# Expert tiles of 256 rows with stationary weights, and down products one tile later

**Profiler page.** The page is one execution under the profiler, slowest core; times in us unless marked ns, Lnnn a source line. Parts: engine busy times, 40 slices in busy tenths (PEclk is TensorE's granted clock), DMA queues, the critical chain, the costliest instruction groups (busy, mean ns, idle before and its releaser), DMA issues. The chain is left out here.

```text
span 1588.0 us, 42685 instructions
## 1 busy us (share of the span) xinstructions
PE 1366.6 (86%) x13344; PEld 1063.3 (67%) x13345; DVE 1180.9 (74%) x3082; ACT 885.0 (56%) x1918; POOL 868.0 (55%) x1279
## 2 busy tenths in 40 slices
PE   1499999999999999999999999962599999999950
PEld 1266777767777776777777676641588888888850
DVE  4567888888888888788888887866666666666647
ACT  1166777777777777777777777652133333333310
POOL 2045577677767767676776776663233333333334
PEclk9999999999999999999999999985799999999985
DMA  6433443444344354444434533300211111111139
GB/s 213 123 100 83 129 118 94 118 118 114 103 126 121 92 133 110 103 110 118 122 88 120 128 98 90 87 24 14 59 48 43 46 43 42 46 43 45 42 94 295
DMA packets 176591, 152.61 MB, mean 96 GB/s; under 512 B 21491, under 2 KB 159097, under 8 KB 176036
## 3 DMA queue, kind: packets, MB, share of 16 engines
q1 hardware_dynamic: 159096, 123.07, 30.1%
q0 software_dynamic: 8448, 16.93, 3.3%
q10 hardware_dynamic: 8880, 10.49, 1.9%
HBM read 89.37 MB, written 61.55 MB: 95 GB/s over the span
## 5 line engine op out<-in xcount | busy, mean ns | idle before, releaser
L988 ACT ACTIVATE probs<-p_exp 128x512 f32<-128x512 f32 x768 | 446.5, 603 | 183.6 <-PE p_exp L812 164.3
L1402 POOL TENSOR_SCALAR_AFFINE_SELECT probs<-probs 128x256 f32<-128x256 f32 (+1 forms) x768 | 365.4, 485 | 286.4 <-ACT probs L988 278.3
L1166 DVE TENSOR_REDUCE mx<-p_max 128x2 f32<-128x512 f32 x512 | 351.4, 687 | 169.9 <-PE p_max L786 168.9
L647 POOL DMA_INDIRECT pair_out<-on,v x136 | 133.6, 982 | 284.7 <-ACT on L557 279.3
L784 PE MATMUL p_max<-kt,qt 96*128 96x256 bf16 x1024 | 198.6, 275 | 40.5 <-DMA kt<-k_parts 19.7
L835 PE MATMUL p_out<-probs,v 128*32 128x256 f32 (+1 forms) x4096 | 221.0, 333 | 14.0 <-POOL probs L1402 7.5
L812 PE MATMUL p_exp<-qt,kt 100*128 100x256 bf16 x1024 | 196.7, 273 | 16.8 <-DMA qt<-max_parts 14.0
L621 DVE TENSOR_TENSOR ot<-ot,p_max 128x512 f32<-128x512 f32 x136 | 93.5, 688 | 125.8 <-PE p_max L508 106.5
L1169 DVE TENSOR_REDUCE mx<-p_max 128x4 f32<-128x512 f32 x256 | 173.2, 676 | 2.1 <-PE p_max L795 2.0
L835 PEld LDWEIGHTS p_out<-probs,v 128*32 128x32 f32 x4096 | 112.4, 109 | 85.4 <-POOL probs L1402 24.4
L1449 POOL DMA_INDIRECT rows_sorted<-h,idx x128 | 137.4, 1074 | 50.7 <-ACT probs L988 28.6
(11 more groups left out here) (169 smaller groups left out, 2757.9 us busy)
## 6 DMA issues: line engine op xcount, KB each, us to landing
qt<-q_parts SPq DMA_DIRECT2D x64, 384.0 KB
q_parts<-part_h SPq DMA_DIRECT2D x96, 128.0 KB, 2.0
kt<-k_parts SPq DMA_DIRECT2D x128, 96.0 KB
v<-rows_sorted SPq DMA_DIRECT2D x136, 65.0 KB, 1.8
q_parts<-part_m SPq DMA_DIRECT2D x64, 128.0 KB, 2.0
kt<-k_parts SPq DMA_DIRECT2D x128, 64.0 KB
qt<-pair_out SPq DMA_DIRECT2D x32, 256.0 KB, 5.4
mods<-mod_rows SPq DMA_DIRECT2D x32, 192.0 KB
```

Of the source, the lines that this page charges most:

```text
L647: nc.gpsimd.indirect_dma_start(pair_out, bass.IndirectOffsetOnAxis(rows_in[:, j.slot, DIM:DIM + 1].bitcast(U32), 0), rows_out[:, j.slot, : ...
L988: nc.scalar.activation(probs[:, g % 2, k, :], p_exp[:, k, :], ACT.Exp, scale=SCALE).then_inc(exp_done.sem, 1)
L1166: m = V.reduce_max(mx[:, w, 1, :, h8:h8 + 1].rearrange("p t o -> p (t o)"), p_max[:, bank, :].rearrange("p (t k) -> p t k", t=2), AX.X, ne ...
L1402: G.affine_select(out=blocks, in_=blocks, compare_op=ALU.is_ge, fill=zero, base=0, pattern=[[0, 2 if k < 2 else 4], [1, P]], channel_multi ...
```

**Timings so far.**

- time, median of 3 runs: 1588.82 us (1579.2 to 2478.22)
- time of the profiled execution: 1589.78 us
- its span in the profile: 1588.0 us
- TensorE busy: 1366.6 us (86%)
- VectorE, ScalarE, GpSimd busy: 1180.9, 885.0, 868.0 us
- first expert product, last down product (chain): 1128.84 us, 1528.16 us
- expert tiles: 136 of 128 rows

**Task.**

```
h = layernorm(x) * (1 + cb) + sb                 # 8192 tokens x 128
logits = h @ router_w.T + router_b               # 8 experts
topv, topi = top_k(logits, 2); gates = softmax(topv)
for e in range(8):
    w = sum(gates * (topi == e))
    hid = silu(h @ gate_w[e].T) * (h @ up_w[e].T)   # 128 -> 512
    acc += w * (hid @ down_w[e].T)                  # 512 -> 128
x = x + gb * acc
```

**Patch.** The tiles have 256 rows, 72 of them, in a ring of 6 places. In the gate and up products the roles are swapped: a 128x128 block of weights is stationary and 256 rows move, so that the result has the hidden features on the partitions and is used as the stationary operand of the down product without a transpose. The four transposes of hid and the copy after them are gone. The tile's expert's weights (gate and up, high and low parts) are copied first to one of two fixed buffers `w_now`: ScalarE copies the 1024 columns of high parts, VectorE the 1024 of low parts, a tile ahead, between their two half tiles of other work. Gate and up are made in two halves of 256 hidden features. The down products of tile j-1 stand behind all gate and up products of tile j. Each tile is stored with two indirect transfers. Loads are issued two tiles ahead. Cut to what matters:

```diff
 K_RUNS = ((0, 3), (3, 2), (5, 1))
 VW = 32
 ROUTED = 2 * NB * SEQ
-REGION = NB * SEQ + P
-RING = 8
+FT = 2 * P
+REGION = NB * SEQ + FT
+RING = 6
 GROUP, FIN_RING = 2, 4
 
-FFN_TILES = -(-(ROUTED // P + NE - 1) // RING) * RING
-LAST_PADS = FFN_TILES - ROUTED // P + 1
-SORTED_ROWS = NE * REGION + LAST_PADS * P
+FFN_TILES = -(-(ROUTED // FT + NE - 1) // RING) * RING
+LAST_PADS = FFN_TILES - ROUTED // FT + 1
+SORTED_ROWS = NE * REGION + LAST_PADS * FT
 RW = DIM + 2
 SKIPPED = 1 << 20
 
@@ -102,6 +103,12 @@
     with ctx:
         def sb(name, shape, dt=F32):
...
 
         xres = sb("xres", [P, TILES * DIM])
 
 
-        qt = sb("qt", [P, 4, HU, SEQ], BF16)
+        qt, w_now = shared(("qt", [P, 4, HU, SEQ], BF16), ("w_now", [P, 2, 2, 2, FF], F32R))
         kt = sb("kt", [P, 4, 2, HU, SEQ], BF16)
         probs = sb("probs", [P, 2, 3, BANK])
         v = sb("v", [P, 2, NT, NH, VW])
@@ -171,7 +178,7 @@
         o = sb("o", [P, NT * NH, 2 * DH])
         on_tok = sb("on_tok", [P, NT, NH * 2 * DH])
         rms_ss = sb("rms_ss", [P, NT * NH])
-        osq = sb("osq", [P, NT * NH, 2 * DH])
+        osq, rows_lo = shared(("osq", [P, NT * NH, 2 * DH], F32), ("rows_lo", [P, 2, FT], F32R))
...
 
 
         lo_weights = kt[:].rearrange("p a t h k -> p (a t h k)").bitcast(F32)
-        wg_lo, wu_lo = lo_weights[:, 0:NE * FF], lo_weights[:, NE * FF:2 * NE * FF]
+        w_lo = lo_weights.rearrange("p (j k) -> p j k", j=2)
+        wg_lo, wu_lo = (w_lo[:, k, :] for k in range(2))
         v_view = v[:].rearrange("p a t h k -> p (a t h k)")
-        rows_in = v_view[:, 0:RING * RW].rearrange("p (r k) -> p r k", r=RING)
-        act_g, hid = (ot[:, j, :, :].rearrange("p (a g) k -> p a (g k)", a=2) for j in range(2))
-        hid_t = rest
-        rows_out = on2[:].rearrange("p t h j d -> p (t h j d)").rearrange("p (r k) -> p r k", r=RING)
+        rows_in = v_view[:, 0:RING * 2 * RW].rearrange("p (r t k) -> p r t k", r=RING, t=2)
+        act_g = ot[:, 0, :, :].rearrange("p (a g) k -> p a (g k)", a=2)
+        hid = (ot[:, 1, :, :], rest[:].rearrange("p a (g k) -> p (a g) k", g=2))
+        rows_out = (probs[:].rearrange("p a b k -> p (a b k)")[:, 0:RING * FT]
+                    .rearrange("p (r t k) -> p r t k", r=RING, t=2))
         table_view = qt[:].rearrange("p a h k -> p (a h k)").bitcast(F32)
...
@@ -397,9 +405,8 @@
         SPLIT_STEPS = 2 * 3 * NE
         p_gate = p_exp[:, 0:2, :]
         p_up = p_max
-        p_hid_t = p_mix
-        p_row_t = p_out[:, 0, 0:P]
-        p_down = p_exp[:, 2, 0:DIM]
+        p_row_t = p_out[:, 0, :]
+        p_down = p_mix[:, :, 0:SEQ].rearrange("p a (t k) -> p a t k", t=2)
         pair_view = probs[:].rearrange("p a b k -> p (a b k)")
...
@@ -454,12 +461,10 @@
 
             sp.wait_ge(tables, 1)
             for e in range(NE):
-                start = sp.value_load(endi[0:1, e:e + 1], min_val=0, max_val=SORTED_ROWS - LAST_PADS * P)
-                if e < NE - 1:
-                    sp.dma_start(rows_sorted[bass.ds(start, P), :], fill[:, :]).then_inc(filled, 16)
-                else:
-                    sp.dma_start(rows_sorted[bass.ds(start, LAST_PADS * P), :].rearrange("(m p) r -> p m r", p=P),
-                                 fill[:].unsqueeze(1).to_broadcast([P, LAST_PADS, RW])).then_inc(filled, 16)
+                start = sp.value_load(endi[0:1, e:e + 1], min_val=0, max_val=SORTED_ROWS - LAST_PADS * FT)
+                pads = (FT if e < NE - 1 else LAST_PADS * FT) // P
+                sp.dma_start(rows_sorted[bass.ds(start, pads * P), :].rearrange("(m p) r -> p m r", p=P),
+                             fill[:].unsqueeze(1).to_broadcast([P, pads, RW])).then_inc(filled, 16)
             sp.wait_ge(tables, TABLE_STEPS)
             sp.wait_ge(filled, 16 * NE)
...
@@ -472,17 +477,18 @@
                     return
                 if not (j.static and j.c < RING):
 
-                    sp.wait_ge(pairs_stored[j.slot], 16 * j.turn)
-                row = sp.value_load(tile_row[0:1, bass.ds(j.n, 1)], min_val=0, max_val=SORTED_ROWS - P)
-                sp.dma_start(rows_in[:, j.slot, :], rows_sorted[bass.ds(row, P), :]).then_inc(rows_loaded[j.slot], 16)
-
-            for c in range(RING):
-                load(Tile(None, c))
-            with sp.Fori(1, FFN_TILES // RING) as reg:
-                for c in range(RING):
-                    load(Tile(reg, c))
+                    sp.wait_ge(pairs_stored[j.slot], 32 * j.turn)
+                row = sp.value_load(tile_row[0:1, bass.ds(j.n, 1)], min_val=0, max_val=SORTED_ROWS - FT)
+                sp.dma_start(rows_in[:, j.slot, :, :], rows_sorted[bass.ds(row, FT), :].rearrange("(t p) r -> p t r", p=P)
+                             ).then_inc(rows_loaded[j.slot], 16)
+
+            def body(j):
+                load(j.plus(2))
...
             for r in range(RING):
-                sp.wait_ge(pairs_stored[r], 16 * (FFN_TILES // RING))
+                sp.wait_ge(pairs_stored[r], 32 * (FFN_TILES // RING))
...
-            def three_passes(to, par, hi, lo, w0):
-                for k, (rows, w) in enumerate(((rows_hi, hi), (rows_hi, lo), (rows_lo, hi))):
-                    m = nc.tensor.matmul(to, rows[:, par, :], w[:, bass.ds(w0, FF)].bitcast(F32R),
-                                         start=(k == 0), stop=(k == 2))
+            def three_passes(to, par, kind, f0):
+                for f in range(2):
+                    for k, (w, rows) in enumerate(((0, rows_hi), (0, rows_lo), (1, rows_hi))):
+                        m = nc.tensor.matmul(to[:, f * FT:(f + 1) * FT], w_now[:, par, w, kind, (f0 + f) * P:(f0 + f + 1) * P],
+                                             rows[:, par, :], start=(k == 0), stop=(k == 2))
                 return m
 
             def body(j):
-                j1, jt, jd = j.plus(1), j.plus(-1), j.plus(-2)
+                j1, jd = j.plus(1), j.plus(-1)
+                if t_active(j1):
+
+                    pe.wait_ge(rows_loaded[j1.slot], 16 * (j1.turn + 1))
+                    t_wait(pe, row_t_ready, j)
+                    for t in range(2):
+                        m = nc.tensor.transpose(p_row_t[:, t * P:(t + 1) * P], rows_in[:, j1.slot, t, 0:DIM], idf[:])
+                    m.then_inc(row_t_ps, 1)
+                for half in range(2):
+                    if t_active(j):
+
+                        if half == 0:
+                            t_wait(pe, row_t_ready, j)
+                            t_wait(pe, high_here, j)
+                            t_wait(pe, low_here, j)
+                        t_wait(pe, gate_done, jd, 2, half + 1)
+                        three_passes(p_gate[:, half, :], j.c % 2, 0, 2 * half).then_inc(gate_ps, 1)
+                        t_wait(pe, hid_ready, jd, 2, half + 1)
+                        three_passes(p_up[:, half, :], j.c % 2, 1, 2 * half).then_inc(up_ps, 1)
+                    if half == 1 and t_active(jd):
+                        wd0 = pe.value_load(tile_exp[0:1, bass.ds(jd.n, 1)], min_val=0, max_val=(NE - 1) * FF)
+                        t_wait(pe, hid_ready, jd, 2, 2)
+                        t_wait(pe, rows_ready, jd.plus(-2))
+                        for t in range(2):
+                            for f in range(FCH):
+                                m = nc.tensor.matmul(p_down[:, jd.c % 2, t, :], hid[jd.c % 2][:, f, t * P:(t + 1) * P],
+                                                     wd[:, bass.ds(wd0 + f * P, P)], start=(f == 0), stop=(f == FCH - 1))
+                        m.then_inc(down_ps, 1)
+
+            tiles(pe, body)
+
+        def ffn_activations(act):
+            def bring_high(j):
                 if t_active(j):
-                    w0 = pe.value_load(tile_exp[0:1, bass.ds(j.n, 1)], min_val=0, max_val=(NE - 1) * FF)
-                if t_active(j1):
-
-                    pe.wait_ge(rows_loaded[j1.slot], 16 * (j1.turn + 1))
-                    t_wait(pe, row_t_ready, j1.plus(-1))
-                    nc.tensor.transpose(p_row_t, rows_in[:, j1.slot, 0:DIM], idf[:]).then_inc(row_t_ps, 1)
-                if t_active(j):
-
-                    t_wait(pe, row_t_ready, j)
-                    t_wait(pe, gate_done, j.plus(-2))
-                    three_passes(p_gate[:, j.c % 2, :], j.c % 2, wg, wg_lo, w0).then_inc(gate_ps, 1)
-                    t_wait(pe, hid_ready, j.plus(-2))
-                    three_passes(p_up[:, j.c % 2, :], j.c % 2, wu, wu_lo, w0).then_inc(up_ps, 1)
-                if t_active(jt):
-                    t_wait(pe, hid_ready, jt)
-                    t_wait(pe, hid_t_ready, jt.plus(-2))
-                    for f in range(FCH):
-                        m = nc.tensor.transpose(p_hid_t[:, jt.c % 2, f * P:(f + 1) * P], hid[:, jt.c % 2, f * P:(f + 1) * P], idf[:])
-                    m.then_inc(hid_t_ps, 1)
-                if t_active(jd):
-                    w0 = pe.value_load(tile_exp[0:1, bass.ds(jd.n, 1)], min_val=0, max_val=(NE - 1) * FF)
-                    t_wait(pe, hid_t_ready, jd)
```

(125 more changed lines are left out.)

**Forecast.** TensorE was taken to bound the expert stage, falling from about 387 to 349 us (72 tiles of 4.85). From 1588.8, less 38, plus 4 outside the loop, came 1555 us, range 1538 to 1596.

**After the run.** Change in run time: -2.4%.

The changed kernel takes 1547.09 us (median of 4 runs, 1543.37 to 1558.6) against 1587.91 us; the ratio is 0.9761, 95% interval 0.9727 to 0.9794. One of the four runs of the kernel before took 2478.22 us, and the ratio is formed without it. The profiled execution took 1543.37 us, its span is 1541.6 us.

The account below looks back on a forecast made before the run.

Parts of the forecast that it names:

- The time and the way it went: Whole kernel: 1555 us, range 1538 to 1596; chances 0.52 faster by over 2%, 0.36 within 2%, 0.12 slower.
- The chain goes through nothing but products: Expert stage: TensorE, busy 99.39 of 100 us, bounds it; removing the transposes of hid takes out 0.88 us per 256 rows.
- The tile after, 4.85 us: Expert stage after the change: a tile of 256 rows takes 4.85 us, times 72 is 349, 38 us gone.
- the twenty-four gate and up passes of 256 columns: Gate and up products of a 256-row tile: 2.66 to 3.1 us, likeliest 2.85, replacing twelve 512-column passes at 2.78.
- the loads of the stationary weights hide under 256 columns: Gate and up passes: each pass's own weight load stays hidden, as with bf16 matmuls of 256 columns at 0.11 us each.
- the feared way to 1635 us: Gate and up passes: unhidden loads make a pass 0.165, the tile 5.96, the stage 429 us; slower by over 2%: chance 0.12.
- Row transposes (0.22) and down products (1.78): Rest of the 256-row tile on TensorE: two row transposes 0.22 us, sixteen down matmuls of 0.11, 1.78 us.
- The tile before, 2.83 to 2.85 us, times 136: Expert stage before the change: 2.83 to 2.85 us per tile, 136 tiles make about 387 us.
- Outside the loop, 4 us more for larger pads, the first copies and the last stores: Outside the expert loop: larger pads, first weight copies and a last tile with two stores add some 4 us.
- VectorE and ScalarE don't stop TensorE: Expert tile of 256 rows: VectorE stays about 3.6 of 4.85 us, ScalarE goes from 1.9 to about 3; neither stops TensorE.
- The down product, put behind the next tile's passes, gives hid time: Order in TensorE's stream: placing the down product behind the next tile's passes gives hid time; no size was given.

**Why the prediction was right, and where it was not.**

The main cause. The change takes two kinds of work off TensorE at once, and the gain needed both. It takes 0.88 us of transposes of hid per 256 rows out of the array's products, and it takes three of four register reads per 256 rows off TensorE's sequencer (before, one for the gate and up products of each 128-row tile and one for its down product; after, one for a 256-row tile). So 256 rows went from 5.88 us (two tiles of 2.94) to 4.91.

In the kernel before the two bounds were nearly equal. With three of four transposes left out alone it took 1589.56 us, no change; with one of its two reads a tile taken out alone, 1572.52, 14 us less; with both, 1531.33, 55 us less. From the other side, the changed kernel took 1605.63 us with its transposes put back and 1576.73 with three reads more in each tile, against 1547.09.

- **The time and the way it went: right.** 1555 us was forecast, in 1538 to 1596; 1547.09 came, ratio 0.9761. But 34 us of gain were forecast and 41 came, and the forecast had only one of the two mechanisms at work, so it is in part luck that the number came so near.
- **"The chain goes through nothing but products", so what leaves them is gained: this step failed as a mechanism.** The forecast took 0.88 us of transposes per 256 rows as gain because TensorE was busy 99.39 of 100 us. That the array was full didn't make it the only bound: the sequencer held 2.87 us a tile by itself, as the run shows that left three of the four transposes out of the old kernel: its row transpose took 0.28 us instead of 0.11 and its first three passes 0.86 instead of 0.70, and the time was the same. The forecast came out because the change relieved the sequencer too, which it hadn't counted.
- **The tile after, 4.85 us: measured 4.905.** The term that was off is the twenty-four gate and up passes of 256 columns: 2.85 was taken, twenty-four at 0.121 are 2.90. That the loads of the stationary weights hide under 256 columns was right; the feared way to 1635 us, in which they don't and a pass takes 0.165, did not open. Row transposes (0.22) and down products (1.78) came as summed.
- **The tile before, 2.83 to 2.85 us, times 136: mis-sized.** The mean tile was 2.94 us, which the count of 646 matmuls in 100 us already said at 19 a tile; the one tile that was read is among the short ones, and the two ahead of it in the same chain took 2.95 and 2.96. The expert part went down by 44.8 us, not 38. Some 32 of these are products: 136 x 2.835 = 386 before, 72 x 4.905 = 353 after. The other 12 are put down to the slow tiles around the loop's turns and to the start: with one read a tile fewer, which removes those slow tiles, the old kernel took 14 us less.
- **Outside the loop, 4 us more for larger pads, the first copies and the last stores: right.** 17.9 us from the first table step to the first gate product became 22.8. The part after the last tile kept its length.
- **VectorE and ScalarE don't stop TensorE: right, with one size off.** VectorE was said to stay at 3.6 us per 256 rows; it has 2.9 (58.62 us in 100, 20.5 tiles), mostly as its copy of 1024 columns takes 0.70 us where the two copies of hid took 0.68 each. ScalarE, with a copy of 1.05 us, has 2.7 of the 3 forecast. With the copies cut to a few columns the kernel took 1544.16 us, no measurable difference.
- **"The down product, put behind the next tile's passes, gives hid time": right, and the largest single effect that was measured.** With the down products ahead of those passes the kernel took 1620.34 us, 73 more, and the tile about 5.95 us instead of 4.91: the rest of ScalarE's copy, its silu of 0.59 and VectorE's multiply of 0.70 then stand in TensorE's way one after another. It is a loss avoided and no part of the gain, as the kernel before had its down product two tiles behind.
- **What stays open.** The old kernel's six gate and up products in 128 rows also take their addresses from a register, those of the changed kernel don't. No run separates what that costs the sequencer from what the reads cost.

**What to carry to other kernels.**

An engine that is busy 99% can still be paced as much by its sequencer. Count the instructions in a long stretch to get the true mean of a tile, as one tile of the chain can be a short one. Then look for places where the first instruction after a register read or a loop's turn takes longer than its like elsewhere, with no semaphore to wait for: there the sequencer may be what is late. If so, count reads of registers beside products, and make a tile so large that one read serves more of them. Before putting a gain down to the work left out, leave that work out of the old kernel alone.

A producer with several engines behind it wants its consumer a whole stage later in TensorE's order, not as soon as possible. Here the place alone was worth 73 us, with the same two buffers for hid.

**What the runs showed of the hardware.**

A read of one number from SBUF into a register of TensorE's queue takes 0.30 us. With the register steps around it the queue's records span 0.5 us for one of the two reads of a tile and 0.7 for the other (1303.3 to 1303.8 and 1304.5 to 1305.2 us, in the old kernel with three of its transposes left out). Three more reads in a tile of 4.91 us made it 5.32.

A float32r pass of 256 columns with a stationary load of its own starts every 0.121 us at a granted clock of 1.00 (the level of 2.4 GHz), and one of 512 columns every 0.23. In the changed kernel's first tile the granted clock was 0.50 (1.2 GHz), as it had been since before TensorE, busy for 4.12 of 20 us (1085 to 1105 us), went without any product for 19.5 (to 1124.5); in that tile six passes of 256 columns took 1.28 us, 0.213 each. The Trainium skill (TensorE: Matmul & The Clock Gate, Back-to-back issue gap) has the gap of a single matmul taken by itself at the full clock as the columns over 2.4 GHz and 2.5 ns more, which gives an estimate of 0.109 us for 256 columns. This case's bf16 matmuls of 256 columns, 0.22 us for two, agree; its float32r passes are 11% above, and there the measurement decides.

A GpSimd store that runs beside VectorE's copy of the weights takes longer. Two stores of the changed kernel, ScalarE's copy (L557) and VectorE's (L636), from its timeline (start us, us, engine and line):

```profile
1301.33 0.98 POOL L680 DMA_INDIRECT pair_out<-probs,v  x1 [2.30 <-ACT probs L579]
...
1301.49 1.05 ACT L557 CAST w_now<-w_hi 128x1024 fp32r x1
...
1302.40 0.69 DVE L636 CAST w_now<-kt 128x1024 fp32r x1 [0.15 <-issue]
...
1302.62 1.33 POOL L680 DMA_INDIRECT pair_out<-probs,v  x1 [0.30 <-issue]
```

The first store, beside ScalarE's copy, took 0.98 us. The second started 0.22 us into VectorE's copy and took 1.33. With both copies cut short no store took over 0.995. The Trainium skill (SBUF — State Buffer, Who interferes with whom) has it that a copy of VectorE in a 2-port mode takes the pair of ports that it shares with GpSimd for the whole instruction; the longer store agrees with that, and so does the copy's speed, 1024 columns in 0.70 us, where a copy of 512 out of PSUM took 0.68. No run shows which mode the copy ran in. GpSimd had time to spare, so the end didn't move.
